# Two attention blocks that divide by the sum after the value product, on narrow operands

## The edit

- A2 and A3 no longer normalise the probabilities. The value operand keeps its heads apart and gets a ninth column per head that is one in the rows of that head, so that the product with the raw exponentials gives the head's sum as well; a chunk of 128 rows touches two or three heads, so its matmul moves 18 or 27 columns in place of 128. `A2.inv` and `A3.inv` then take the reciprocal of the 16 sums and multiply the 128 context columns. A transposition (`nT`), a copy (`cnT`) and a matmul with the output weights (`out`) follow.
- The values are only transposed (`turn_values`), not multiplied by the output weights.
- Scores are matmuls of 32 rows of query and keys for each quarter. A3 computes its query (`A3.q`) with weights centred by TensorE (`wq3c`); the four matmuls of `f3q` are gone, as are the four spreads of `k2`, in place of which there is one.
- In A3 all four quarters subtract the maximum on VectorE and take one exponential over 308 columns; before, quarter 0 took four exponentials of 77.
- F1 takes the row's maximum of the centred, unscaled row, beside the reciprocal root on GpSimd, and leaves out the rounding step's second instruction; the constant is taken off in the copies after the transposition. The two transpositions are fp32 in place of bf16.
- `ORDER` is a new list throughout, with the same `WARM`.

```diff
-SUBTRACTED = {"A0": (1, 3), "A2": (1, 3), "A3": (1, 2, 3)}
+SUBTRACTED = {"A0": (1, 3), "A2": (1, 3), "A3": (0, 1, 2, 3)}
...
-    "T1": "v0 bTb v2 w2b w3b A0.pb A2.pb F2.sp0 A3.pb A0.up",
-    "O": "F0.out A1.out F1.out F2.out F3.out A0.out A2.out A3.out",
-    "X": "cT wmean simnorm w3sim w3mid ctc A0.xT F0.xT F0.logits F0.pickT A1.xT F1.xT A2.xT A2.q F2.xT F2.gate F2.combT A3.xT "
+    "T1": "v0 bTb v2 w2b w3b A0.pb A2.pb A2.out F2.sp0 A3.pb A3.out A0.up",
+    "O": "F0.out A1.out F1.out F2.out F3.out A0.out A2.va A3.va",
...
-           "A2.ob": "A2.out", "A2.oc": "A2.out", "A3.ob": "A3.out", "A3.oc": "A3.out", "F2.o0": "F2.out", "F2.o1": "F2.out"}
+           "A2.vb": "A2.va", "A2.vc": "A2.va", "A3.vb": "A3.va", "A3.vc": "A3.va", "F2.o0": "F2.out", "F2.o1": "F2.out"}
...
-            def fold_keys(q):
-                wait("spread_k3", SPREAD[f"g.k3q{q}", None])
-                wait("wq3_centred")
-                bank = free(f"f3q{q}")
-                filled(mm(bank.tile[:, 0:SB], wq3_mid[:, :],
-                          spread["k3"][:, q * HB:(q + 1) * HB, :].rearrange("p h c -> p (h c)")), bank)
-            def fold_values(k, group):
-                kept_as, w = ("v2", "wo2") if k == "A2" else ("k3", "wo3")
+            def wq3_centred():
+                if new(loaded["att23"], 16):
+                    pe.wait_ge(loaded["att23"], 16)
+                wait("centre_ready")
+                bank = free("wq3c")
+                filled(mm(bank.tile[:, 0:D], centre[:, :], W["wq3"]), bank)
+            def turn_values(k, group):
+                kept_as = "v2" if k == "A2" else "k3"
                 wait("spread_" + kept_as, QUARTERS - 1)
-                stage = f"w{k[1]}{group}"
-                bank = free(stage)
-                heads = spread[kept_as][:, :, :].rearrange("p h c -> p (h c)")
-                lo_n, hi_n = GROUPS[group]
-                for n in range(lo_n, hi_n):
-                    if n == lo_n + 2:
-                        yield
-                    lo, hi = CUTS[n]
-                    cols = slice((n - lo_n) * D, (n - lo_n + 1) * D)
-                    biased = k == "A2" and n == 0
-                    last = mm(bank.tile[0:hi - lo, cols], heads[:, lo:hi], W[w], stop=not biased)
-                    if biased:
-                        last = mm(bank.tile[0:CTX, cols], ones[:, 0:CTX], W["bo2"], start=False)
-                filled(last, bank)
+                turn(f"w{k[1]}{group}", None, spread[kept_as][:, :, :].rearrange("p h c -> p (h c)"), group)
...
-                if k == "F1":
-                    if new(s_ident_b, 1):
-                        pe.wait_ge(s_ident_b, 1)
-                    last = pe.transpose(bank.tile[:, 0:P // 2].bitcast(BF16), xq[:, t, :], ident_b[:, :])
-                else:
-                    if new(loaded["base"], 16):
-                        pe.wait_ge(loaded["base"], 16)
-                    last = pe.transpose(bank.tile[:, 0:P], x[:, t, :] if k in LATE else xh[:, t, :], ident)
+                if new(loaded["base"], 16):
+                    pe.wait_ge(loaded["base"], 16)
+                rows = x if k in LATE else xhq if k == "F1" else xh
+                last = pe.transpose(bank.tile[:, 0:P], rows[:, t, :], ident)
...
-                    wait("spread_k2", SPREAD[f"g.k2q{q}", None])
-                    last = mm(bank.tile[:, 0:SB], qT[:, t, :],
-                              spread["k2"][:, q * HB:(q + 1) * HB, :].rearrange("p h c -> p (h c)"))
+                    wait("spread_k2")
+                    rows = slice(q * HB * DH, (q + 1) * HB * DH)
+                    last = mm(bank.tile[:, 0:SB], qT[rows, t, :], spread["k2"][rows, :, :].rearrange("p h c -> p (h c)"))
                 else:
-                    drained("A3.xT", t)
+                    drained("A3.q", t)
                     free(stage, t)
-                    drained(f"f3q{q}")
-                    last = mm(bank.tile[:, 0:SB], xT[:, t, :], A3[:, q * SB:(q + 1) * SB])
+                    wait("spread_k3", SPREAD[f"g.k3q{q}", None])
+                    rows = slice(q * HB * DH, (q + 1) * HB * DH)
+                    last = mm(bank.tile[:, 0:SB], qT[rows, t, :],
+                              spread["k3"][rows, q * HB:(q + 1) * HB, :].rearrange("p h c -> p (h c)"))
...
+                lo, hi = CUTS[GROUPS[group][0]][0], CUTS[GROUPS[group][1] - 1][1]
+                needed = range(lo // SB, (hi - 1) // SB + 1)
+                if k != "A0":
+                    for q in needed:
+                        if q not in SUBTRACTED[k]:
+                            drained(f"{k}.s{q}", t)
+                    for n in sorted((EXPS[f"{k}.e{q}", t] for q in needed if q in SUBTRACTED[k]), reverse=True):
+                        wait("exp_" + k, n)
+                    turn(f"{k}.p{group}", t, pr[:, t, :], group)
+                    return
...
                 for n in range(*GROUPS[group]):
                     if n == GROUPS[group][0] + 2:
                         yield
                     rows = CUTS[n][1] - CUTS[n][0]
-                    last = mm(bank.tile[:, 0:D], pT[0:rows, t, n, :], B[0:rows, n, :], start=(k != "A0" and n == 0),
-                              stop=(n == NCH - 1))
+                    if k == "A0":
+                        last = mm(bank.tile[:, 0:D], pT[0:rows, t, n, :], B0[0:rows, n, :], start=False,
+                                  stop=(n == NCH - 1))
+                    else:
+                        h0, h1 = CUTS[n][0] // CTX, (CUTS[n][1] - 1) // CTX + 1
+                        last = mm(bank.tile[:, h0 * (DH + 1):h1 * (DH + 1)], pT[0:rows, t, n, :],
+                                  B23[k][0:rows, n, h0:h1, :].rearrange("p h e -> p (h e)"), start=(n == 0),
+                                  stop=(n == NCH - 1))
                 if group == LAST_GROUP:
                     filled(last, bank)
+            def turn_attended(k, t):
+                drained(k + ".va", t)
+                bank = free(k + ".nT", t)
+                filled(pe.transpose(bank.tile[:, 0:P], att[:, t, :], ident), bank)
+            def a2_out(t):
+                bank = free("A2.out", t)
+                mm(bank.tile[:, 0:D], ones[:, :], W["bo2"], stop=False)
+                yield
+                drained("A2.nT", t)
+                filled(mm(bank.tile[:, 0:D], attT[:, t, :], W["wo2"], start=False), bank)
+            def a3_out(t):
+                drained("A3.nT", t)
+                bank = free("A3.out", t)
+                filled(mm(bank.tile[:, 0:D], attT[:, t, :], W["wo3"]), bank)
...
-                    last = pe.transpose(bank.tile[:, n * 64:(n + 1) * 64].bitcast(BF16),
-                                        hq[:, t, n * P:(n + 1) * P], ident_b[:, :])
+                    last = pe.transpose(bank.tile[:, n * P:(n + 1) * P], th[:, t, n * P:(n + 1) * P], ident)
...
+            def c_wq3():
+                bank = full("wq3c")
+                copied(act.activation(wq3_mid[:, :], bank.tile[:, 0:D], Copy, scale=float(DH) ** -0.5), bank)
...
+                                          scale=scale, accum_out=rs[:, t, head] if k == "A0" else None)
...
+            def c_attended(k, t):
+                bank = full(k + ".nT", t)
+                copied(act.activation(attT[:, t, :], bank.tile[:, 0:P], Copy), bank)
...
+            def spread_quarters():
+                drained("k2")
+                inc(pool.tensor_tensor(spread["k2"][:, :, :], kept["k2"][:, :].unsqueeze(1).broadcast_to([P, HB, CTX]),
+                                       W["in_quarter"].unsqueeze(2).broadcast_to([P, HB, CTX]), ALU.mult), "spread_k2")
+            def head_rows():
+                pool.wait_ge(loaded["low"], 16)
+                for k in ("A2", "A3"):
+                    pool.tensor_copy(B23[k][:, :, :, DH], W["head_rows"].rearrange("p (n h) -> p n h", h=H))\
+                        .then_inc(s_head_rows, 1)
...
             def f1_norm(t):
 
+                after(mean_done["F1", t])
+                n = link(dve.tensor_scalar(xh[:, t, :], x[:, t, :], mv[:, t, 0:1], None, ALU.subtract))
+                yield
+                after(n)
+                n = link(dve.tensor_reduce(sc[:, t, 4:5], xh[:, t, :], AX.X, ALU.max, apply_absolute_value=True))
+                yield
                 wait("rstd_ready", NTH["F1.rstd", t])
-                n = link(dve.tensor_scalar(xh[:, t, :], x[:, t, :], mv[:, t, 0:1], rstd[:, t:t + 1],
-                                           ALU.subtract, ALU.mult))
-                yield
-                after(n)
-                n = link(dve.tensor_reduce(sc[:, t, 4:5], xh[:, t, :], AX.X, ALU.max, apply_absolute_value=True))
-                yield
-                after(n)
-                n = link(dve.tensor_scalar(sc[:, t, 4:5], sc[:, t, 4:5], 1e-5, 1.0 / 127.0, ALU.max, ALU.mult))
+                after(n)
+                n = link(dve.tensor_scalar(sc[:, t, 4:5], sc[:, t, 4:5], rstd[:, t:t + 1], 1e-5, ALU.mult, ALU.max))
                 yield
```

(103 more changed lines are left out.)

182 lines of the change are left out of this document (65 added, 117 removed), and 9 rows, old and new, of the table BANK_FILLS.

## What the kernel has to compute

```python
# third layer: 16 heads of 8, 77 context rows
Q = jnp.einsum('bxd,hde->bhxe', x, Wq) + bq[None, :, None, :]
K = jnp.einsum('byd,hde->bhye', y, Wk) + bk[None, :, None, :]
V = jnp.einsum('byd,hde->bhye', y, Wv) + bv[None, :, None, :]
attn = jax.nn.softmax(jnp.einsum('bhxe,bhye->bhxy', Q, K) * scale, axis=-1)
ctx = jnp.einsum('bhxy,bhye->bhxe', attn, V)
ctx = jnp.transpose(ctx, (0, 2, 1, 3)).reshape(B, Lx, H * hs)
return ctx @ Wo + bo
# fourth layer: kh serves as keys and as values, no biases
score = jnp.einsum('bldn,bmdn->blmn', qh, kh) / jnp.sqrt(jnp.float32(HEAD_DIM))
attn = jax.nn.softmax(score, axis=2)
x = jnp.einsum('blmn,bmdn->bldn', attn, kh).reshape(b, l, DIM)
return x @ Wo.T
# second layer's feed-forward block: rows are quantised before each product
scale = 127.0 / jnp.clip(jnp.max(jnp.abs(x), axis=-1, keepdims=True), 1e-05)
xq = jnp.clip(jnp.round(x * scale), -128.0, 127.0) / scale
```

## The kernel as it stood

| | before |
|---|---|
| median of 3 runs | 125.44 us (124.8 to 126.35) |
| the profiled execution's own time | 125.77 us |
| its span on core 3, the slowest | 124.0 us |
| busy: PE / PEld / DVE | 110.9 / 94.9 / 90.0 us |
| busy: ACT / POOL | 62.4 / 36.9 us |
| chain that ended last: PE / DVE / issue | 60% / 22% / 5% of the span |

### One profiled run, no edit

The page is one execution under the profiler, slowest core; times in us unless marked ns, Lnnn a source line. Parts: engine busy times, 40 slices in busy tenths (PEclk is TensorE's granted clock), DMA queues, the critical chain, the costliest instruction groups (busy, mean ns, idle before and its releaser), DMA issues.

```text
span 124.0 us, 2477 instructions; the slowest of 8 cores (121.2 to 124.0 us)
## 1 busy us (share of the span) xinstructions
PE 110.9 (89%) x841; PEld 94.9 (77%) x841; DVE 90.0 (73%) x359; ACT 62.4 (50%) x227; POOL 36.9 (30%) x66
## 2 busy tenths in 40 slices
PE   6879999999999999987894899999999998699750
PEld 4559788999999999976563555879999884499530
DVE  1650698696398659548899679964999999986471
ACT  4121999774226304645553479962442127964230
POOL 5340006043004968015800215450100013641310
PEclk9986999999999999999999999999999999999999
DMA  4699999960000000000000000000000000000001
GB/s 111 178 338 317 332 296 334 349 269 17 5 0 0 0 0 5 0 0 0 3 5 3 0 0 0 0 3 5 0 0 0 5 3 0 0 0 0 0 11 37
DMA packets 2389, 8.14 MB, mean 66 GB/s; under 512 B 507, under 2 KB 1224, under 8 KB 1992
## 3 DMA queue, kind: packets, MB, share of 16 engines
q1 hardware_dynamic: 2232, 7.77, 19.4%
q10 hardware_dynamic: 144, 0.20, 0.5%
HBM read 7.84 MB, written 0.13 MB: 64 GB/s over the span
## 4 chain that ended last, share of the span: by engine, by line
PE 60%; DVE 22%; issue 5%; POOL 5%; ACT 4%; DMA 2%; POOLq 0%; ACTq 0%; DVEq 0%
PE psum_S L426 26%; PE psum_O L426 18%; PE psum_T L426 6%; PE psum_T L434 5%; DVE mx L1462 3%; POOL rstd L1171 3%; ACT pr L1023 2%; DMA ctx<-in_ctx 2%; PE psum_X L560 2%; DVE x L1436 2%; PE psum_X L426 2%; DVE pr L1475 2%; DVE stat L1394 1%; DVE rs L1483 1%; POOL pr L1189 1%
## 5 line engine op out<-in xcount | busy, mean ns | idle before, releaser
L1171 POOL TENSOR_TENSOR rstd<-ve,half 128x1 f32<-128x1 f32 x16 | 9.3, 586 | 51.2 <-DVE ve L1402 51.0
L1189 POOL TENSOR_TENSOR pr<-pr,ri 128x308 f32<-128x308 f32 x18 | 12.6, 708 | 24.0 <-DVE ri L1488 23.6
L426 PE MATMUL psum_O<-B,pT 128*128 128x128 f32 (+1 forms) x120 | 16.4, 277 | 0.0
L1462 DVE TENSOR_REDUCE mx<-psum_S 128x4 f32<-128x308 f32 x24 | 11.2, 470 | 6.7 <-PE psum_S L426 6.6
L426 PE MATMUL psum_S<-xT,pack_top 128*128 128x128 f32 x120 | 15.7, 278 | 0.0
L426 PEld LDWEIGHTS psum_O<-B,pT 128*128 128x128 f32 (+1 forms) x120 | 14.9, 192 | 0.2 <-ACT pT L1031 0.2
L426 PEld LDWEIGHTS psum_S<-xT,pack_top 128*128 128x128 f32 x120 | 14.5, 192 | 0.0
L1031 ACT ACTIVATE pT<-psum_T 128x512 f32<-128x512 f32 (+1 forms) x18 | 9.4, 530 | 6.0 <-PE psum_T L434 6.0
L434 PE MATMUL psum_T<-pack_base,pr 128*128 128x128 f32 (+1 forms) x60 | 9.5, 278 | 1.2 <-POOL pr L1189 1.2
L426 PE MATMUL psum_S<-A,xT 128*128 128x308 f32 x32 | 10.2, 429 | 0.4 <-ACT xT L1004 0.4
L1023 ACT ACTIVATE pr<-psum_S,mx 128x77 f32<-128x77 f32 x32 | 9.9, 339 | 0.8 <-DVE mx L1462 0.8
(11 more groups left out here) (271 smaller groups left out, 262.3 us busy)
## 6 DMA issues: line engine op xcount, KB each, us to landing
pack_top<-in_w_top SPq DMA_DIRECT2D x1, 1736.0 KB, 21.3
pack_top<-in_w_top SPq DMA_DIRECT2D x1, 1116.0 KB, 12.0
pack_top1b<-in_w_top1b SPq DMA_DIRECT2D x1, 1024.0 KB, 14.9
pack_ff<-in_w_ff SPq DMA_DIRECT2D x1, 768.0 KB, 7.6
pack_tern<-in_w_tern SPq DMA_DIRECT2D x1, 768.0 KB, 16.4
pack_att<-in_w_att SPq DMA_DIRECT2D x1, 521.5 KB, 17.2
pack_wq<-in_w_wq SPq DMA_DIRECT2D x1, 512.0 KB, 5.8
pack_wo<-in_w_wo SPq DMA_DIRECT2D x1, 512.0 KB, 9.1
```

Of the source, the lines that this page charges most:

```text
L426: return pe.matmul(out, stationary, moving, start=start, stop=stop, skip_group_check=True)
L1171: inc(pool.tensor_tensor(rstd[:, t:t + 1], ve[:, t:t + 1], half[:, :], ALU.pow), "rstd_ready")
L1189: inc(pool.tensor_tensor(p, p, inv, ALU.mult), f"normed_{k}_pool")
L1462: last = dve.tensor_reduce(mx[:, t, heads], s, AX.X, ALU.max, negate=True)
```

## A guess before measuring

It took the softmax of the third and fourth attention to bound the kernel where changed; 4.4 us there, 0.8 us on TensorE and 0.8 us in F1 sum to 6.0 us off 125.4, so 119.4 us, between 116.3 and 123.0.

## Measured

The kernel now needs 11.8% more time.

| | before | after |
|---|---|---|
| median | 125.56 us (124.8 to 126.35, 4 runs) | 140.15 us (139.81 to 140.75, 4 runs) |
| ratio, 95% interval | | 1.118 (1.112 to 1.124) |
| profiled execution, its longest core | 125.77 us, 124.0 us | 139.81 us, 137.7 us |
| busy: PE / DVE / ACT / POOL | 110.9 / 90.0 / 62.4 / 36.9 us | 122.2 / 83.7 / 59.6 / 27.1 us |

The account below looks back on a forecast made before the run.

Parts of the forecast that it names:

- partly filler: Third and fourth attention: the softmax binds, and TensorE's busy time there is partly filler; no size given.
- the products that would go: TensorE: four products folding A3's keys, 2.5 us, go against some 0.7 us for centring and two queries; 0.8 us overall.
- The value products: A2 and A3: four value matmuls took 0.89 us; little counted for narrowness, since probabilities must still be loaded as weights.
- Softmax off VectorE: A2 and A3: sum reductions, most reciprocals and normalisation leave, against a new row of 1.2 us per tile; 2.2 us less each.
- counter-case: A2 and A3: narrow matmuls cost like wide, new row open, first half delayed; gives back 5 us, about 124.5; 0.17 within 2%.
- Ternary block: F1 loses a 0.43 us pass before each tile's transposition and one small pass, against slower fp32 transpositions: 0.8 us gained.

## Afterwards

### Why the prediction was wrong

The prediction was 119.4 us, 116.3 to 123.0, with 0.04 for slower; it came out at 140.15 us.

**The step that failed: TensorE's clock was taken as given.** The prediction said that TensorE's busy time in the attentions was partly filler, and treated it as slack. It named the products that would go and set a gain of 0.8 us for them. With the change every core ran 25 to 38 us at the lower of its two levels, 1.2 in place of 2.4 GHz, against 0 to 3.5 us before. On the slowest core the mean was 0.873 over 137.7 us, so 35 us at half clock; if all of that was bound by TensorE, it cost 17 us (an estimate from these two numbers). The shown number is this: 68 added filler matmuls of 0.11 us, set where TensorE waits and without use for the result, brought the kernel from 140.15 to 128.75 us and the time at half clock down to 0 to 5 us a core. So 11.4 of the 14.6 us lost are the clock's, the main cause of the slower kernel.

**Which part of the change lost it.** Widening the value products from 18 or 27 columns back to 144 and nothing else gave 132.12 us, 8.0 us less; taking the scores back to 128 rows alone gave 136.18 us, 4.0 us less. Both together gave 131.28 us, 8.9 us less, with full clock in both attentions on every core. With wide value products alone, most cores still lost the clock in the third attention; with wide scores alone, all lost it in the fourth. A third part is a gap of the ternary block, in which the fourth attention's folded keys had been computed; it stayed with both edits. The products alone do not do it either: with all of them thin and only the gaps filled, the clock mostly held. In the attentions it fell where thin products and gaps came together, in the ternary block in a gap alone, and mending either the products or the gaps brought most of the time back. Recorded busy time does not tell any of this: between 76 and 99 us TensorE was busy 23.0 of 23 us at clock 0.50, with 103 instructions finished where the kernel before finished 192. The Trainium skill says (page "TensorE: Matmul & The Clock Gate", section "What's actually happening") that the half rate is the default state and that activity releases it. The two levels agree with the trace. In this trace the recorded busy share alone does not tell which level is granted: an engine with a full record stayed at the half rate for 23 us, while the same number of wider matmuls brought the time at half clock from 25 to 38 us a core down to 4 to 14.

**The value products: small gain forecast, none found, right.** At full clock 20 instructions of 18 to 27 columns take 2.31 us, 20 of 144 columns 2.62 us. Against 144 columns, narrowing saved 0.3 us a tile; against the 128 columns of the kernel before, 0.11 us an instruction, it saved nothing, and it cost the clock.

**The scores: not priced at all.** Four products of 32 rows take 0.80 us, over 128 rows 2.35 us. The prediction missed a saving of 1.5 us a tile on TensorE. It was no gain here: giving it back made the kernel 4.0 us faster.

**Softmax off VectorE, 4.4 us forecast: the work went, the time did not.** VectorE is busy 6.3 us less and GpSimd 9.8 us less. The prediction took both attentions as bound by the softmax; in the kernel before, the chain runs through it in the third attention only from 72.7 to 82.3 us, and from there to 100.5 us through TensorE's own work. What the change gave at full clock shows in the kernel with the 68 added fillers. One core of each kernel, both with the first residual (a block's output added to `x`) done at 28.0 us and a mean clock of 1.000, end their residuals at:

| residual of | before | change with fillers |
|---|---|---|
| second layer's attention, tile 1 | 56.9 | 56.0 |
| ternary block, tile 1 | 69.7 | 67.8 |
| third attention, tiles 0 and 1 | 80.2, 84.7 | 79.0, 84.7 |
| third layer's feed-forward block, tile 1 | 101.1 | 100.4 |
| fourth attention, tiles 0 and 1 | 109.9, 113.3 | 108.3, 115.3 |
| last result | 119.6 | 120.3 |

The fourth attention's first tile came 0.9 us sooner after the block before it (7.9 against 8.8 us), its second 2.7 us later (14.9 against 12.2 us). The third attention took 16.9 us to its second tile, against 15.0. That is not the fillers' doing: with the wide value products and no added filler, a core at full clock there took 16.9 us as well (68.4 to 85.3 us), of which the wider products explain 0.6 us at most. The new row of division, transposition, copy and product stood open in the second tile. The prediction had named that, at the end of both tiles and with a delayed first half, as its counter-case; here the first half was not delayed. In place of 4.4 us gained stand 1.9 us lost in the third attention and 1.4 us between the block before the fourth and the last result (19.9 against 18.5 us). Against them stand 0.9 us gained ahead of the ternary block, 1.0 us in it and 0.7 us in the third layer's feed-forward block, so that the core ends 0.7 us behind. Two single links of that row were tried, twelve old fillers ahead of the last output product and a bank shared with the transposed probabilities. Taking either away moved nothing; behind the bank another wait stood 0.1 us away. Which order would free the row was not found.

**Ternary block, 0.8 us forecast: about right, with the clock held.** From the second attention's residual to its own, 11.8 us against 12.8 us, with the new fillers in it. Without fillers its gap was the first place where the clock fell.

**What stays open.** With the clock mostly held by the added fillers, the kernel is 2 to 3% slower than before, while a core in step is 0.7 us behind (table). Part of the rest may be that the slowest of eight cores counts: in most of the changed kernels' profiled executions one or two cores finished the first attention's residual some 3 us late, at 30.9 to 31.4 us, with 16 instructions of their first weight products in about 4 us in place of 2.4 us, and before none was later than 30.1 us. One of them, at 31.3 us, was the slowest core of the changed kernel; the half-clock time above leaves this loss out, since the clock of the views reads full there. With five fillers there one profiled execution had no late core, as had one of a kernel without them, and no gain was measured. How the rest is shared was not settled.

### What to carry to other kernels

Before making matmuls thinner or fewer, look at what they do for TensorE's clock. A product of 18 columns took as long as one of 128, so there was nothing to win. If the chain then shows TensorE busy without a break, count its instructions and read the granted clock before believing it. When work is taken off a kernel with fillers, set new fillers in the gaps together with the change, else the comparison measures the clock. And a shorter softmax of the first tile was worth nothing here, as the row behind it stood open in the second.

### What the runs showed of the hardware that was not expected

- The clock stayed at half level while TensorE's record was full: 23.0 of 23 us busy, clock 0.50, with value products of 18 to 27 columns, 32-row scores, transpositions and a few others.
- Full clock came back on that core (core 0) at 99 us, after it had gone over to matmuls of 128 rows and 128 columns at 95 us. The cores shared the loss out differently: 0, 1, 6 and 7 were at half for longer in the third attention, 2 to 5 in the fourth.
- Four fp32 products of 32 rows in four row groups take 0.80 us together, 2.35 us over 128 rows one after the other.
- The first matmuls of an execution ran at half speed for longer on some cores: 16 instructions took 4.02 us on one core and 2.36 us on another of the same execution, and the clock column read 1.00 on both.
